# Attention with adaptive norms, SwiGLU and a quantized second block on one core: one stretch's key sums on TensorE alone, the norm's low parts on GpSimd, K staged earlier, and the last tile's projections in four banks

### Which function is being tuned?

```python
def _ada_rmsnorm(x, t, gamma_w, beta_w):
    return (t @ gamma_w.T)[:, None, :] * _rmsnorm(x) + (t @ beta_w.T)[:, None, :]
def _attention(x, W_q, W_k, W_v, W_o):
    q = split(x @ W_q.T); k = split(x @ W_k.T); v = split(x @ W_v.T)
    attn = jax.nn.softmax(scale * jnp.einsum('bnqd,bnkd->bnqk', q, k), axis=-1)
    o = jnp.einsum('bnqk,bnkd->bnqd', attn, v)
    return o.transpose(0, 2, 1, 3).reshape(b, l, dm) @ W_o.T
x = x + a_alpha * _attention(_ada_rmsnorm(x, t, attn_gamma_w, attn_beta_w), W_q, W_k, W_v, W_o)
x = x + f_alpha * _swiglu(_ada_rmsnorm(x, t, ffn_gamma_w, ffn_beta_w), gate_w, hidden_w, out_w, out_b)
# second layer: h = val * gelu(gate) of the norm; y = (quantized h) @ (ternary down_w).T + x
```

### What was edited?

- The key blocks that GpSimd adds ahead of TensorE's sum are now set per stretch by ADDS: three adds in every stretch but the fourth (k = 3), which has none. There TensorE sums the four key blocks itself, with 16 matmuls in the program where it had 4; each is recorded twice in the trace.
- GpSimd instead of VectorE makes the four low parts of the next tile's norm, after stretches 2 and 3.
- The low row of maxima for even stretches is sent by SyncE instead of ScalarE. ScalarE stages K at step 5 instead of 6.
- In the last tile the output projections 2 and 3 go to the two banks of the shifted scores; nine of twelve matmuls of all four come ahead of the last group's.

```diff
--- before.py
+++ after.py
@@ -46,7 +46,8 @@
 
 MODS_AT = ((1, 5), (2, 1), (3, 0), (3, 7))
 HI_AT = ((3, 2), (3, 3), (3, 5), (4, 0))
-LO_AT = ((3, 3), (3, 5), (3, 7), (4, 2))
+HI_EARLY = 3
+ADDS = (3, 3, 3, 0, 3, 3, 3, 3)
 PROJECT = (2, 2, 2, 2, 2, 2, 0, 0)
 PROJECT_LATE = (0, 0, 3, 3, 3, 3, 0, 0)
 
@@ -512,12 +513,11 @@
             dve.tensor_tensor(mrow[:, 1], shared_bank(b, ("row", n, 0))[0:4, 0:256], mrow[:, 0],
                               ALU.subtract).then_inc(s_ml, 1)
 
-        def rows_place(act_, b, n):
+        def row_place(eng, b, n, a):
             o, (i, u) = OCT * b + n, place_of(n)
-            for a, made in ((0, s_mh), (1, s_ml)):
-                act_.wait_ge(made, o + 1)
-                act_.dma_start(QK[96 + a:97 + a, i, 0, :, 256 * u:256 * u + 256].bitcast(F),
-                               mrow[:, a].bitcast(F)).then_inc(s_mr, 16)
+            eng.wait_ge((s_mh, s_ml)[a], o + 1)
+            eng.dma_start(QK[96 + a:97 + a, i, 0, :, 256 * u:256 * u + 256].bitcast(F),
+                          mrow[:, a].bitcast(F)).then_inc(s_mr, 16)
 
         def shifted(pe, b, k, r):
 
@@ -538,14 +538,18 @@
             act_.wait_ge(s_E, 8 * o + r + 1)
             if r == 0:
                 at_least(act_, s_PV, o - 1)
-                at_least(act_, s_acc, 3 * (o - 1))
+                at_least(act_, s_sum, o - 1)
             half, hh = r // 4, r % 4
             act_.activation(PT[k % 2][:, 2 * half:2 * half + 2, hh],
                             bank[E_BANK[r % 2]][:, :].rearrange("p (t q) -> p t q", t=2), ACT.Exp).then_inc(s_exp, 1)
 
+        def adds_before(b, k):
+
+            return sum(ADDS) * b + sum(ADDS[:k])
+
         def add_keys(pool, b, k):
 
-            o = OCT * b + k
+            o, n = OCT * b + k, adds_before(b, k)
             src = [PT[k % 2][:, kt].rearrange("p h q -> p (h q)") for kt in range(4)]
             to = acc[:, :, :].rearrange("p h q -> p (h q)")
             pool.wait_ge(s_exp, 8 * o + 4)
@@ -554,10 +558,9 @@
             if k == 0:
                 norm_mul(pool, b + 1, 0)
             pool.wait_ge(s_exp, 8 * o + 8)
-            pool.wait_ge(s_acc, 3 * o + 1)
-            pool.tensor_tensor(to, to, src[2], ALU.add).then_inc(s_acc, 1)
-            pool.wait_ge(s_acc, 3 * o + 2)
-            pool.tensor_tensor(to, to, src[3], ALU.add).then_inc(s_acc, 1)
+            for i in range(1, ADDS[k]):
+                pool.wait_ge(s_acc, n + i)
+                pool.tensor_tensor(to, to, src[i + 1], ALU.add).then_inc(s_acc, 1)
 
         def values(pe, b, k):
 
@@ -578,11 +581,16 @@
         def key_sums(pe, b, k):
 
             o = OCT * b + k
-            pe.wait_ge(s_acc, 3 * o + 3)
+            if ADDS[k]:
+                pe.wait_ge(s_acc, adds_before(b, k + 1))
+            if ADDS[k] < 3:
+                pe.wait_ge(s_exp, 8 * o + 8)
             to = take_shared(pe, b, ("sum", k, 0))
-            for hh in range(4):
-                mm = pe.matmul(to[32 * hh:32 * hh + 32, 0:256],
-                               ones[:, 0:DH], acc[:, hh], start=True, stop=True)
+            parts = ([acc] if ADDS[k] else [PT[k % 2][:, 0]]) + [PT[k % 2][:, kt] for kt in range(ADDS[k] + 1, 4)]
+            for i, part in enumerate(parts):
+                for hh in range(4):
+                    mm = pe.matmul(to[32 * hh:32 * hh + 32, 0:256], ones[:, 0:DH], part[:, hh],
+                                   start=(i == 0), stop=(i == len(parts) - 1))
             mm.then_inc(s_sum, 1)
 
         def reciprocals(dve, b, k):
@@ -612,10 +620,14 @@
             eng.wait_ge(s_oh, GR * b + g + 1)
             eng.tensor_tensor(O[:, 1, g], Of[:, :], O[:, 0, g], ALU.subtract).then_inc(s_ol, 1)
 
+        def out_bank(b, m):
+
+            return bank[E_BANK[m - 2] if b == B - 1 and m >= 2 else PJ_BANK[m % 2]]
+
         def attn_out(pe, jobs, b, m, first=0, last=12):
             i, _ = job(jobs, b, f"O{m}")
-            to = bank[PJ_BANK[i]]
-            if first == 0:
+            to = out_bank(b, m)
+            if first == 0 and (b < B - 1 or m < 2):
                 bank_free(pe, jobs, b, f"O{m}")
             for k in range(first, last):
                 g, (a, c) = k // 3, THREE[k % 3]
@@ -671,10 +683,10 @@
                 values(pe, b, OCT - 1)
                 attn_out(pe, jobs, b, 1, 0, 9)
                 key_sums(pe, b, OCT - 1)
-                attn_out(pe, jobs, b, 0, 9, 12)
-                attn_out(pe, jobs, b, 1, 9, 12)
-                attn_out(pe, jobs, b, 2)
-                attn_out(pe, jobs, b, 3)
+                attn_out(pe, jobs, b, 2, 0, 9)
+                attn_out(pe, jobs, b, 3, 0, 9)
+                for m in range(KT):
+                    attn_out(pe, jobs, b, m, 9, 12)
 
         def act_A(act_, b, last):
             jobs = JOBS_LAST if last else JOBS_TILE
@@ -696,12 +708,14 @@
 
             for k in range(OCT):
                 for r in range(8):
-                    if r == 6 and k % 2 == 1 and (k < 4 or not last):
+                    if r == 5 and k % 2 == 1 and (k < 4 or not last):
                         stage_k(k // 2, 1)
                     probs(act_, b, k, r)
                     if r == 4 and (k + 1 < OCT or not last):
                         rows_hi(act_, b, k + 1)
-                        rows_place(act_, b, k + 1)
+                        row_place(act_, b, k + 1, 0)
+                        if k % 2 == 0:
+                            row_place(act_, b, k + 1, 1)
                     if r == 6 and k == 0:
                         norm_copy(act_, b + 1, shared_index(b, ("norm_rows", 0, 0)))
                     if r == 1 and k % 2 == 1 and (k < 4 or not last):
@@ -739,8 +753,6 @@
                         residual(dve, b - 1, 3)
                     if r == 0 and k in (3, 5, 7):
                         group_norm(dve, b, (k - 3) // 2)
-                    if (k, r) in LO_AT:
-                        norm_lo(dve, b + 1, 0, LO_AT.index((k, r)))
             reciprocals(dve, b, OCT - 1)
             group_norm(dve, b, 3)
             group_lo(dve, b, 3)
@@ -753,18 +765,26 @@
 
             if m == 0:
                 dve.wait_ge(s_xr, 16 * (b + 1))
-            src, free = job_done(dve, JOBS_LAST if b == B - 1 else JOBS_TILE, b, f"O{m}")
+            _, free = job_done(dve, JOBS_LAST if b == B - 1 else JOBS_TILE, b, f"O{m}")
+            src = out_bank(b, m)
             dve.scalar_tensor_tensor(out=xr[:, m], in0=src[:, :], scalar=mod(b, A_A, m), in1=xr[:, m],
                                      op0=ALU.mult, op1=ALU.add).then_inc(free, 1)
 
         def pool_A(pool, b, last):
             norm_newton(pool, b + 1)
             for k in range(OCT):
-                add_keys(pool, b, k)
+                if ADDS[k]:
+                    add_keys(pool, b, k)
                 if k in (2, 4, 6):
                     group_lo(pool, b, (k - 2) // 2)
                 if k < 3:
                     norm_mul(pool, b + 1, k + 1)
+                if k == 2:
+                    for kt in range(HI_EARLY):
+                        norm_lo(pool, b + 1, 0, kt)
+                if k == 3:
+                    for kt in range(HI_EARLY, KT):
+                        norm_lo(pool, b + 1, 0, kt)
             if not last:
                 squares(pool, b + 2)
 
@@ -801,6 +821,8 @@
             at_least(sp, s_store, 16 * b)
             sp.dma_start(flat(xr), x[b]).then_inc(s_xr, 16)
             for k in range(OCT):
+                if k % 2 == 1 and (k + 1 < OCT or not last):
+                    row_place(sp, b, k + 1, 1)
                 if k % 2 == 1 and (k < 4 or not last):
                     stack_job(k // 2)
                 if k == 5:
@@ -1399,7 +1421,8 @@
             for tt in range(4):
                 v_read(act_, JOBS_FIRST, 0, tt)
             rows_hi(act_, -1, OCT)
-            rows_place(act_, -1, OCT)
+            for a in range(2):
+                row_place(act_, -1, OCT, a)
             for hh in range(4):
                 act_.wait_ge(s_stk[0][hh], STACK)
             for which in range(2):
```

### What does the profiler show before the change?

The page is one execution under the profiler, slowest core; times in us unless marked ns, Lnnn a source line. Parts: engine busy times, 40 slices in busy tenths (PEclk is TensorE's granted clock), DMA queues, the critical chain, the costliest instruction groups (busy, mean ns, idle before and its releaser), DMA issues.

```text
span 2784.1 us, 38594 instructions
## 1 busy us (share of the span) xinstructions
PE 2721.3 (98%) x14394; PEld 2140.9 (77%) x14394; DVE 1616.3 (58%) x2369; ACT 1161.8 (42%) x1858; POOL 944.8 (34%) x787
## 2 busy tenths in 40 slices
PE   8999999999998999999999999999999999999998
PEld 6677677677666888888888888888877777777775
DVE  6876876876774343434344444444766666666666
ACT  4544554554553343434444343434433333333331
POOL 3867867867864020202111121303020220220200
PEclk9999999999998999999999999999999999999999
DMA  5433423423444110101010100031100010010001
GB/s 178 100 85 92 106 79 94 106 77 100 100 129 140 43 53 0 53 0 53 0 53 0 53 15 38 21 130 60 51 33 16 31 46 16 31 46 16 31 31 46
DMA packets 53348, 163.55 MB, mean 59 GB/s; under 512 B 9184, under 2 KB 9696, under 8 KB 43616
## 3 DMA queue, kind: packets, MB, share of 16 engines
q1 hardware_dynamic: 52192, 161.26, 18.9%
q10 hardware_dynamic: 1024, 0.53, 0.1%
HBM read 85.73 MB, written 25.17 MB: 40 GB/s over the span
## 4 chain that ended last, share of the span: by engine, by line
PE 91%; DVE 6%; ACT 1%; DMA 1%; issue 1%; ACTq 0%; SPq 0%; POOL 0%; DVEq 0%; POOLq 0%
PE bank L844 50%; PE bank L870 13%; PE bank L399 4%; PE bank L1009 4%; PE bank L530 3%; PE bank L625 3%; PE bank L414 3%; PE bank L484 3%; PE bank L574 3%; DVE negmax L491 2%; DVE h L359 2%; DVE Of L597 1%; PE bank L584 1%; PE bank L298 1%; PE bank L248 1%; PE bank L1338 1%
## 5 line engine op out<-in xcount | busy, mean ns | idle before, releaser
L844 PE MATMUL bank<-h,up 128*128 128x512 f32 x6144 | 1431.5, 391 | 0.3 <-issue 0.3
L844 PEld LDWEIGHTS bank<-h,up 128*128 128x128 f32 x6144 | 1149.9, 188 | 240.8 <-issue 1.0
L543 ACT ACTIVATE PT<-bank 128x512 f32<-128x512 f32 x512 | 297.1, 599 | 275.1 <-PE bank L530 258.8
L870 PE MATMUL bank<-hidden,dn 128*128 128x512 f32 x1536 | 367.6, 389 | 0.0
L900 DVE TENSOR_TENSOR prod<-bank,act 128x512 f32<-128x512 f32 x128 | 88.5, 692 | 473.1 <-PE bank L844 473.1
L491 DVE TENSOR_REDUCE negmax<-bank 128x1 f32<-128x512 f32 x512 | 336.2, 679 | 40.9 <-PE bank L484 40.2
L861 ACT ACTIVATE act<-bank 128x512 f32<-128x512 f32 x256 | 153.2, 598 | 493.8 <-PE bank L844 345.2
L870 PEld LDWEIGHTS bank<-hidden,dn 128*128 128x128 f32 x1536 | 288.3, 188 | 59.8
L322 POOL TENSOR_TENSOR nrm<-nrm 128x4 f32<-128x4 f32 x69 | 20.0, 291 | 882.3 <-DVE nrm L312 878.7
L1074 ACT ACTIVATE act<-hid 128x512 f32<-128x512 f32 x128 | 80.9, 632 | 362.2 <-DVE hid L1096 362.2
L530 PEld LDWEIGHTS bank<-QK 98*128 98x128 f32 x1024 | 181.8, 191 | 64.2 <-issue 17.9
(11 more groups left out here) (120 smaller groups left out, 3031.3 us busy)
## 6 DMA issues: line engine op xcount, KB each, us to landing
QK<-stage SPq DMA_DIRECT2D x384, 128.0 KB, 2.3
xr<-x SPq DMA_DIRECT2D x24, 1024.0 KB, 4.8
xn<-x SPq DMA_DIRECT2D x23, 1024.0 KB, 4.8
x<-xr SPq DMA_DIRECT2D x16, 1024.0 KB, 3.9
rawB<-wB SPq DMA_DIRECT2D x16, 768.0 KB, 5.9
rawC<-wC SPq DMA_DIRECT2D x16, 512.0 KB, 3.7
out<-xr SPq DMA_DIRECT2D x7, 1024.0 KB, 3.9
rawD<-wD SPq DMA_DIRECT2D x8, 512.0 KB, 5.7
```

The lines of the kernel that those rows point to most:

```text
L543: act_.activation(PT[k % 2][:, 2 * half:2 * half + 2, hh], bank[E_BANK[r % 2]][:, :].rearrange("p (t q) -> p t q", t=2), ACT.Exp).then_inc ...
L844: mm = pe.matmul(bank[to][:, :], up[:, p, a, D * half + 128 * kt:D * half + 128 * kt + 128], h[:, par, c, kt], start=(k == 0), stop=(k == 11))
L870: mm = pe.matmul(bank[Y_BANK[m]][:, :], dn[:, p, a, 128 * m:128 * m + 128], hidden[:, p, c], start=(first and k == 0), stop=(last and k == 2))
```

### How fast was the old version?

| | |
|---|---|
| time, median of 3 | 2784.41 us (2780.64 to 2785.28) |
| the profiled execution's own time | 2785.89 us |
| its span | 2784.1 us |
| TensorE busy | 2721.3 us, 98% |
| VectorE busy | 1616.3 us, 58% |
| ScalarE busy | 1161.8 us, 42% |
| GpSimd busy | 944.8 us, 34% |
| chain that ended last | PE 91%, DVE 6%, ACT 1%, DMA 1%, issue 1% |
| granted TensorE clock | 0.992 of full speed |

### Faster or slower?

Change in run time: -1.0%.

The changed kernel takes 2755.81 us (median; 2754.05 to 2757.36) against 2784.32 us for the kernel before, measured beside it: a ratio of 0.990, 95% interval 0.9888 to 0.9913. That is 28.5 us less, about 1.0%. One of the four runs of the experiment with the low parts back on VectorE was slow, with 3886.6 us at a granted clock of 0.655, and is left out of its median.

A forecast was written before the change was run, and what follows sets the result against it. TensorE was taken to bound most of the attention stage, with VectorE's low parts holding the third to fifth stretch. Some 15 us over seven tiles plus 5 us at the last tile's end made 20 us less: 2765 us, range 2752 to 2779.

The forecast's parts named there:

- ScalarE's relief: Attention stage: ScalarE's earlier K staging and the row issue that SyncE takes give back 0.5 us per tile.
- TensorE's longer sums: Fourth stretch's key sums on TensorE grow from 8 to 32 recorded matmuls, costing about 1.3 us more per tile.
- About 3 us per tile: Third to fifth stretch: key-row transposes come 22.4 us apart over two stretches, 9.7 for the next; about 3 us return.
- The 5.7 us of VectorE's low parts: VectorE's low parts of the norm (L359) hold 5.7 us of each tile's chain of waits; not all comes back.
- Seven tiles times 2.2 us: Attention stage: the net gain of 2.2 us per tile gives some 15 us over seven tiles.
- The end of the last tile: Last tile's output projections: 18 of 30 fill TensorE's idle time, 12 remain; 5 us saved after some wait for VectorE.
- The strongest counter-case: GpSimd's low parts late for the fifth stretch's projection, extra sums pure cost: about 2792 us; slower by over 0.2%: 0.06.

### Why was the prediction right within its range, and which of its steps missed?

The forecast was 2765 us (2752 to 2779); measured were 2755.8, near the lower end of the range: 28.5 us were gained where 20 were summed. The main cause of the gain, in two halves: in the seven full tiles VectorE no longer holds up the row maxima of the fourth stretch (3.0 us per tile back, 0.6 more from ScalarE's relief, 1.3 paid for TensorE's longer sums, 15.8 us in all), and in the last tile, where TensorE has too little work to fill its waits, it waits less in nearly every part and so runs at a higher clock (15.0 us, 6.1 of them from the four banks).

**About 3 us per tile were lost there and come back: right.** The distance of the fourth and fifth row transposes was 12.99 us and is 10.03.

**The 5.7 us of VectorE's low parts were read as their price: right as to where the wait is, incomplete as to its cause.** A low part takes 0.67 us beside an idle GpSimd; the four of a tile took 1.44, 1.47, 1.97 and 1.06 us beside its work, and each ended 0.54 to 0.56 us after the GpSimd instruction in which it had begun, so it waited for that one. Two edits shorten this distance, and they overlap:

- Leaving out GpSimd's adds of the fourth stretch, with the low parts still on VectorE, brought it from 12.99 to 11.30 us, so 1.7.
- Moving the low parts to GpSimd, with its adds kept in all stretches, brought it to 10.01 us, so all 3.0. After the adds had been left out, the move brought it from 11.29 to 10.03, so 1.3.

So the move alone is enough for this distance, and the silence is needed for the next one, as the paragraph after this shows. The Trainium skill, SBUF — State Buffer, section "Who interferes with whom", says that a VectorE instruction with two SBUF inputs contends with a GpSimd instruction that reads SBUF. The trace agrees: 0.67 us alone, up to 1.98 us beside the adds.

**TensorE's longer sums cost 1.3 us per tile: right.** The distance that holds them grew from 9.57 to 10.84 us. But the forecast counted them as a price alone. With GpSimd's adds kept in all stretches the kernel took 2796.8 us, 41 us more than the changed one, because the last low part then waited behind three more adds of 2.4 us, and the distance was 15.9 us. The low parts on GpSimd pay only together with the sums on TensorE. Alone, the sums moved to TensorE changed nothing that could be measured (ratio 0.9993): 1.7 us back against 1.3 us more.

**ScalarE's relief is worth 0.5 us per tile: right in kind, half the size.** With ScalarE's rows and staging as before, plain tiles were 1.0 us longer: 0.6 between the second and third transpose and 0.4 between the fourth and fifth, where ScalarE is the next limit. TensorE's plain step there would be 9.46 us and it has 10.03. In the window from 283.3 to 294.3 us of the changed kernel (length, then busy time of PE, PEld, DVE, ACT and POOL) ScalarE is busy for 9.62 of 11 us, where the same part of the kernel before had 8.94:

```profile
283.30:294.30 11.00, 10.55 (x84) 7.42 (x82) 10.18 (x17) 9.62 (x20) 10.59 (x8) 1.00 0.06 14
```

**Seven tiles times 2.2 us give 15: right,** 15.8 were measured.

**The end of the last tile gives 5 us: right, slightly small.** It gave 6.06 us. With two banks put back the kernel took 6.4 us more. TensorE still waits 5.3 us for VectorE's last group, but 18 projections now fill most of it.

**The last tile's stretches were not priced at all: the step that failed.** The sum took seven tiles and the end of the eighth; the stretches of the eighth gave 9.0 us more. In spans 31.8 us came where 20 were summed, and these 9.0 are most of the 11.8 us between. The last tile has no projections of a next tile from the fifth stretch on, so TensorE waits there for others. The fourth-to-fifth distance fell by 3.9 us instead of 3.0.

The move of the low parts is the largest piece of it. With them put back on VectorE, and the rest of the change kept, the last tile took 92.6 us instead of 85.5: 2.3 of the 7.1 us lie between the fourth and fifth transposes (11.30 and 9.01 us), 2.3 between the fifth and sixth (12.26 and 9.93) and 2.4 behind the seventh (17.02 and 14.64). No low part stands behind the fifth transpose, but TensorE, which had been busy for 1.90 of the 3.6 us ahead of it, was at the lower clock there. The same 37 matmuls took 3.60 us instead of 1.90; windows of that run and of the changed kernel (length, busy time and count of PE, PEld, DVE, ACT, POOL, clock, DMA share, GB/s):

```profile
816.90:820.50 3.60, 3.60 (x37) 1.72 (x40) 0.69 (x1) 1.09 (x2) 0.00 (x0) 0.50 0.20 46
```

```profile
804.20:806.10 1.90, 1.90 (x37) 1.15 (x40) 0.74 (x2) 1.09 (x2) 0.00 (x0) 1.00 0.91 202
```

A smaller piece is a transfer. SyncE sent the next input and the weights of the next stage while rows of maxima were on their way: a row took 5.3 and 4.6 us to land. In the change SyncE has a row of its own to send first and so starts these loads behind it, a side effect of the row's move. With only those loads sent late, the kernel before had its last tile shortened by 3.5 us in the trace. In the whole time 2.7 us were seen, with an interval that includes no change. So the mechanism is shown by the traces, and its worth of about 3 us is an estimate from one trace. With ScalarE's rows put back the last tile of the changed kernel was 3.0 us longer, but 1.1 of these lie in the two distances that ScalarE lengthens in every tile, so at most 1.9 us speak for the transfer. The Trainium skill, DMA: Bandwidth & Descriptors, section "Issuing engines are not separate DMA queues", says that transfers of several issuing engines run on the same 16 DMA engines and interleave. The trace agrees: a row sent by ScalarE took 5.3 us beside SyncE's loads of 1 MB and 768 KB (385 GB/s in that stretch), and the first row of the first tile 2.3 us beside SyncE's pieces of 128 KB (200 GB/s). The 16 DMA engines were busy in both, for 94% and 89%, so the busy share alone does not tell the delay.

**The clock was left out too.** Over the last tile the granted clock was 0.86 of full speed before and is 0.98. Windows of the two kernels from the last tile's first transpose to the next stage (length, busy time and count of PE, PEld, DVE, ACT, POOL, clock, DMA share, GB/s), before and after:

```profile
780.70:881.20 100.50, 85.50 (x603) 57.68 (x602) 63.93 (x89) 48.77 (x88) 75.16 (x38) 0.86 0.40 127
```

```profile
764.40:849.90 85.50, 77.91 (x627) 53.55 (x626) 57.59 (x84) 48.48 (x88) 71.99 (x39) 0.98 0.47 149
```

TensorE ran 24 matmuls more in 7.6 us less busy time, and was idle for 7.6 us instead of 15.0: of the 15 us, by these windows, one half is idle time that went and the other the same work done faster. One fall of the clock in the kernel before: TensorE is busy for 1.38 and 1.24 of 3 us, and the clock goes from 1.00 to 0.50, the lower level, 1.2 GHz:

```profile
818.00:821.00 3.00, 1.38 (x7) 0.90 (x6) 3.00 (x4) 1.22 (x3) 2.92 (x2) 1.00 0.89 206
821.00:824.00 3.00, 1.24 (x7) 0.88 (x7) 2.59 (x4) 0.83 (x2) 0.85 (x1) 0.65 0.89 202
824.00:827.00 3.00, 3.00 (x21) 1.63 (x24) 2.28 (x4) 1.22 (x3) 0.37 (x1) 0.50 0.93 300
```

Near that level (clock 0.50 and 0.54 in their windows) two groups of 32 value matmuls took 3.6 and 3.5 us in the kernel before, instead of 1.9. Fewer waits thus give back more than their own length. Which wait brings back how much of the clock was not separated: every run that put a wait back also put back some of the lower clock (0.93 with two banks at the end, 0.91 with the low parts on VectorE, 0.94 with ScalarE's rows put back), so their shares of 6.3, 7.1 and 3.0 us overlap and add up to more than 15.0.

**The strongest counter-case, late low parts that leave the longer sums as pure cost, did not come** in the changed kernel; the late low parts came at once when GpSimd's adds were put back (fifth-to-sixth distance 15.9 us instead of 10.8). Its time of 2792 us was also summed a little low: seven times 1.3 us on 2784.4 are 2793.5.

### What carries over to other kernels?

Before work is moved off an engine, look at what the same instruction takes when the neighbour is idle: part of its length can be the neighbour's doing. Silencing the neighbour and moving the work are then two ways to partly the same gain, with separate prices, and their worths do not add up: try each alone. Price the last tile of a pipelined stage by its own rows, since it lacks the work that hides waits in the others. When a small transfer is waited for, see which large loads another engine sends at that moment, and hold them back if they have time.

### What did the runs show of the hardware?

- VectorE's subtraction of two 128x512 fp32 tiles in SBUF took 0.67 us with GpSimd idle, 1.04 to 1.99 us beside GpSimd's work. It waited for the GpSimd instruction in which it began: in all 32 cases of the kernel before it ended 0.54 to 0.56 us after that one. The next GpSimd instruction, where one followed at once, paid too: an add of 128x1024 took 2.83 or 2.70 us instead of 2.38, and a subtraction of 128x512 took 1.72 instead of 1.28. VectorE's row maxima, which read PSUM, took 0.62 to 0.69 us throughout.
- A row sent by ScalarE landed after 2.3 to 2.5 us in the first tile, beside transfers of 128 KB that kept the DMA engines 89% busy, and after 4.5 to 5.3 us while 1 MB and 768 KB loads were in flight.
- In the last tile the granted clock was 0.86 when TensorE waited often and 0.98 when it waited less, with the same kind of work.
